# Four graph layers in one kernel: the last layer's head reordered, masks later, plain copies as GpSimd sums, x in quarters

### What is the reference?

```python
def _L0_gnn_ref(x, adjacency_mask, Wq, Wk, Wv, Wo, bo):   # layers 0 and 3, HEADS = 4
    q = split_heads(x @ Wq)
    k = split_heads(x @ Wk)
    v = split_heads(x @ Wv)
    sim = jnp.einsum('bhid,bhjd->bhij', q, k) * scale
    sim = jnp.where(adjacency_mask[:, None, :, :], sim, neg)
    attn = jax.nn.softmax(sim, axis=-1)
    out = jnp.einsum('bhij,bhjd->bhid', attn, v)
    ...
    return out @ Wo + bo

# layer 1: the same with 8 heads, a norm with gamma and beta of its own ahead, and the diagonal added to the mask

def _L2_gnn_ref(h, adj, W, bW, attn, A_w, fc_w, g1_w, g2_w, gbias):
    Wh = jnp.einsum('bni,hoi->bhno', h, W) + bW[None, :, None, :]
    e = jnp.einsum('bhno,hop->bhnp', Wh, attn)
    scores = jnp.einsum('bhnp,bhmp->bhnm', e, Wh)
    A_mat = jnp.tanh(jnp.where(adj[:, None, :, :], scores, 0.0))
    hp = jax.nn.relu(jnp.einsum('bhnm,bhmo->bhno', A_mat, Wh))
    cat = jnp.transpose(hp, (0, 2, 1, 3)).reshape(hp.shape[0], hp.shape[2], -1)
    ha = cat @ A_w.T
    hf = h @ fc_w.T
    coeff = jax.nn.sigmoid(hf @ g1_w.T + ha @ g2_w.T + gbias)
    return hf * coeff + ha * (1.0 - coeff)

# x is (16, 512, 256) float32, adj (16, 512, 512) bool; four times:
h = jnp.maximum(_layernorm(x, axis=-1), 0.0)
x = x + layer(h, adj, ...)
```

### What does the change do?

- x of the first graph comes in four transfers, one of each row tile; weights, adj and the second graph's x follow in another order. Statistics wait for each quarter, and TensorE's transposes of the normed rows wait for each tile.
- The warm-up of 48 transposes is split: 32 at once, 16 after the first quarter of x, 8 after the reciprocal root. Three refills of 16 in slots 0 and 1 of the last layer are gone.
- In layer 0 the second graph's h chunks are no longer waited for by the first head's transposes; they take other banks, and VectorE's part is in slot 0.
- In the last layer the second graph's norm is in slot 0 and 1 and its h chunks are in slot 1 (before: ahead of slot 0, and in slot 0). Its first mask is made after the gated layer's last `ha_full`, its second in slot 0.
- In the gated layer the plain copy `hf_full` is not taken from PSUM by VectorE but is the sum of high and low part, made by GpSimd. `side_work` has a fifth point at the end of a slot, and the chunks h, hf, gate stand at other points.

```diff
--- before.py
+++ after.py
@@ -70,9 +70,9 @@
 
     staged_in, hi_made, lo_made = sems
 
-    def stage(sync):
+    def stage(sync, only=None):
         for n, (moves, _, _, _) in enumerate(loads):
-            for to, source in moves:
+            for to, source in moves if only in (None, n) else ():
                 sync.dma_start(to, source).then_inc(staged_in[n], 16)
 
     def make_hi(act, n):
@@ -122,7 +122,7 @@
     OT_RING = max(PAIRS_OF) + 1
     LATER_PIECES, LATER_QKV = 16, 12
     EMPTY = (2, 0)
-    WARM_UP, REFILL = 48, 16
+    WARM_UP, REFILL = (32, 16, 8), 16
 
 
     def layer_of(n):
@@ -157,7 +157,7 @@
     NORM_AT = {s + 1: n + BATCHES for s, n in Y_AT.items() if n + BATCHES < ALL_BATCHES}
     H_AT = {s + 1: n for s, n in NORM_AT.items()}
     if not sources:
-        H_AT[0] = 1
+        H_AT[1] = 1
 
     REFILL_AT = {SLOT[START[BATCHES - 1]] + 1, SLOT[START[BATCHES]] - 1} if later else set()
     H_SLOT = {n: s for s, n in H_AT.items()}
@@ -217,7 +217,7 @@
         n = NUMBER[chunk]
         kind, batch, part = chunk
         if n < len(BEFORE):
-            return n % BEFORE_BANKS
+            return n % BEFORE_BANKS if n < 6 or not sources else (0, 3, 2)[n - 6]
         if kind == "y" and batch == ALL_BATCHES - 1 and part == 1:
             return TAIL_BANK
         if kind == "q" and KQ_AT[batch][0] == KQ_AT[batch][1]:
@@ -302,7 +302,7 @@
     later_lo = sem("later_lo")
     weights_hi = sem("weights_hi")
     weights_lo = [sem(f"weights_lo{n}") for n in range(3)]
-    x_loaded = [sem(f"x_loaded{i}") for i in range(BATCHES)]
+    x_loaded = [sem(f"x_loaded{i}") for i in range(RT + 1)]
     stored = sem("stored")
     mask_blank = sem("mask_blank")
     mask_ready = sem("mask_ready")
@@ -469,11 +469,14 @@
         free(sync)
         if sources:
             x, adj = (source.rearrange(rows, p=P) for source in sources)
-            for b in range(BATCHES):
-                sync.dma_start(res[:, b], x[b]).then_inc(x_loaded[b], 16)
-                if b == 0:
-                    stage(sync)
-                sync.dma_start(adj_sb[:, b], adj[b]).then_inc(common.adj_loaded[b], 16)
+            for q in range(RT):
+                sync.dma_start(res[:, 0, q], x[0][:, q]).then_inc(x_loaded[q], 16)
+            stage(sync, QK)
+            sync.dma_start(adj_sb[:, 0], adj[0]).then_inc(common.adj_loaded[0], 16)
+            sync.dma_start(res[:, 1], x[1]).then_inc(x_loaded[RT], 16)
+            stage(sync, V)
+            stage(sync, W_OUT)
+            sync.dma_start(adj_sb[:, 1], adj[1]).then_inc(common.adj_loaded[1], 16)
         else:
             stage(sync)
 
@@ -554,7 +557,7 @@
             if own_norm(n):
                 pool.wait_ge(centred, own_through(n))
             else:
-                pool.wait_ge(normed_done, n + 1)
+                pool.wait_ge(normed_done, RT * (n + 1))
             nc.gpsimd.tensor_tensor(
                 res[:, n % BATCHES], res[:, n % BATCHES],
                 bias_row[:, layer_of(n)].unsqueeze(1).to_broadcast([P, RT, DIM]), ALU.add,
@@ -587,8 +590,12 @@
                 output_lo(pool, nc.gpsimd, done)
             if now is not None and now % 2 == 0 and now // 2 + 1 in START:
                 residual(BATCH_OF[now // 2])
+            if s == 0 and before:
+                reciprocal_root(1)
             if ahead is not None:
                 normalise(ahead // 2, ahead % 2, 1)
+            if s == 0 and before:
+                first_mask(1)
             if s in NORM_AT:
                 reciprocal_root(NORM_AT[s])
             if s in MASK_AT:
@@ -608,8 +615,8 @@
         def begin(step):
             if step == 0:
                 reciprocal_root(0)
-                for n in range(BATCHES):
-                    first_mask(n)
+            else:
+                first_mask(0)
 
         def rest(follow):
             if sources:
@@ -623,8 +630,6 @@
                     normalise(0, group, a)
             if sources:
                 first_mask(1)
-            if before:
-                reciprocal_root(1)
             for s in range(LAST):
                 slot(s, follow)
 
@@ -773,6 +778,9 @@
         def norm_means(n, again, rows_):
 
             for q in range(RT):
+                if sources and n == 0:
+
+                    dve.wait_ge(x_loaded[q], 16)
                 step = nc.vector.bn_stats(stats[:, q], rows_[:, q])
             step.then_inc(stats_done, 1)
 
@@ -785,8 +793,10 @@
             if n >= BATCHES:
 
                 dve.wait_ge(front_read, through("y", n - BATCHES, 1))
+            elif sources and n > 0:
+                dve.wait_ge(x_loaded[RT], 16)
             elif sources:
-                dve.wait_ge(x_loaded[n], 16)
+                pass
             else:
                 before.rows_added(dve, n)
             if n > 0:
@@ -812,9 +822,8 @@
                 dve.wait_ge(front_done, through("h", n - 1, 1))
             rows_ = normed_x if own_norm(n) else res[:, n % BATCHES]
             for q in range(RT):
-                step = nc.vector.tensor_scalar(normed_x[:, q], rows_[:, q], mean_var[own_norm(n)][:, q, 0:1],
-                                               rstd[:, q:q + 1], ALU.subtract, ALU.mult)
-            step.then_inc(normed_done, 1)
+                nc.vector.tensor_scalar(normed_x[:, q], rows_[:, q], mean_var[own_norm(n)][:, q, 0:1],
+                                        rstd[:, q:q + 1], ALU.subtract, ALU.mult).then_inc(normed_done, 1)
 
         def front(chunk):
             kind, n, part = chunk
@@ -896,6 +905,8 @@
 
             if ahead is not None and not late:
                 next_masks()
+            if s == 0 and sources:
+                recip(0, 1, 1)
             if done is not None:
                 output_lo(dve, nc.vector, done)
             if s in H_AT and before:
@@ -906,6 +917,11 @@
             pT_rest(head, 1)
             if s in H_AT and sources:
                 norm_last(H_AT[s])
+            if s == 0 and sources:
+                for chunk in BEFORE[7:]:
+                    front(chunk)
+            if s == 0 and before:
+                norm_first(1)
             for chunk in early_chunks(s):
                 front(chunk)
             if ahead is not None and not late:
@@ -953,7 +969,6 @@
                 recip(0, 1, 1)
                 for chunk in STEPS[5]:
                     front(chunk)
-                norm_first(1)
             else:
                 for n in range(4):
                     mask_scores(0, step - 3, n)
@@ -977,10 +992,7 @@
                 for a in range(2):
                     recip(0, 0, a)
                 begin(4)
-                recip(0, 1, 1)
                 for chunk in BEFORE[6:7]:
-                    front(chunk)
-                for chunk in BEFORE[7:]:
                     front(chunk)
             for s in range(LAST):
                 slot(s, follow)
@@ -994,8 +1006,11 @@
             _, n, part = chunk
             if part == 0:
 
-                pe.wait_ge(normed_done, n + 1)
+                pe.wait_ge(normed_done, RT * n + 1)
             for q in range(RT):
+                if part == 0 and q > 0:
+
+                    pe.wait_ge(normed_done, RT * n + q + 1)
                 mm = nc.tensor.transpose(bank(chunk)[:, q * P:(q + 1) * P], normed_x[:, q, part * P:(part + 1) * P], ident[:])
             return mm
 
@@ -1131,7 +1146,7 @@
                 pe.wait_ge(probs_ready, 4 * h + 4 + 2 * (1 - h % 2))
                 if h == 0:
 
-                    pe.wait_ge(front_read, len(BEFORE))
+                    pe.wait_ge(front_read, through("v", 0, 0))
             i = RT * h + t
             if at_the_end(h) and t >= BANKS:
 
@@ -1161,6 +1176,9 @@
                 elif h > 0:
 
                     pe.wait_ge(oT_copied, h)
+                else:
+
+                    pe.wait_ge(front_read, len(BEFORE))
 
             for i in (HI, LO):
 
@@ -1176,9 +1194,6 @@
 
                 pe.wait_ge(front_read, bank_read(OWN_BANK, s))
                 keep_busy(rows_ps, REFILL)
-            if s == 1 and before:
-
-                keep_busy(oT_ps, REFILL)
             if ahead is not None and s not in LATE_SCORES:
                 scores(ahead // 2, ahead % 2, s)
             transpose(head, 0)
@@ -1188,10 +1203,7 @@
             if s == 0 and before:
 
                 before.rows_added(pe, BATCHES - 1)
-                keep_busy(oT_ps, REFILL)
             for chunk in early_chunks(s) + late_chunks(s):
-                if s == 0 and before and chunk[0] == "h" and chunk[2] == 0:
-                    keep_busy(oT_ps, REFILL)
                 front(chunk, s)
             if follow is not None and s >= FOLLOW:
                 follow.pe(pe, 2 * (s - FOLLOW))
@@ -1230,7 +1242,13 @@
         def rest(follow):
             if before is None:
                 pe.wait_ge(common.ident_made, 2)
-                keep_busy(rows_ps, WARM_UP)
+                keep_busy(rows_ps, WARM_UP[0])
+
+                pe.wait_ge(x_loaded[0], 16)
```

(40 more changed lines are left out.)

### Where does the old version spend its time?

How to read it: one execution, slowest core, us unless ns; L and a number is a source line. 1 busy time by engine, 2 the same in 40 slices (tenths; PEclk the granted TensorE clock), 3 DMA queues, 4 the chain that set the end, 5 groups by cost and what they waited for, 6 DMA issues and landing times.

```text
span 545.9 us, 7966 instructions; the slowest of 8 cores (539.4 to 545.9 us)
## 1 busy us (share of the span) xinstructions
PE 489.4 (90%) x2856; PEld 398.8 (73%) x2856; DVE 359.3 (66%) x788; ACT 340.3 (62%) x708; POOL 254.0 (47%) x276
## 2 busy tenths in 40 slices
PE   6978885998889999968899989999999989799795
PEld 6755674877667778747788868888787867678685
DVE  3785689668988886886546555553354565968853
ACT  2578766686789985977355454554434435569863
POOL 1486458362855632564426414436343344536340
PEclk9899999999999999998899999999999989999989
DMA  7101100000000000140140000000000020000011
GB/s 192 41 4 56 38 20 20 1 2 1 0 2 0 2 1 2 29 165 0 40 136 0 1 1 1 0 1 0 1 1 1 1 78 0 11 1 1 2 40 39
DMA packets 12679, 12.70 MB, mean 23 GB/s; under 512 B 1632, under 2 KB 10976, under 8 KB 12640
## 3 DMA queue, kind: packets, MB, share of 16 engines
q1 hardware_dynamic: 12640, 12.20, 7.6%
HBM read 11.14 MB, written 1.05 MB: 22 GB/s over the span
## 4 chain that ended last, share of the span: by engine, by line
PE 47%; ACT 23%; DVE 18%; issue 6%; POOL 4%; DMA 1%; SPq 0%; DVEq 0%; POOLq 0%; ACTq 0%
ACT L_probs L688 10%; PE L_front_ps L1597 9%; PE L_scores_ps L1597 7%; PE L_hp_ps L1987 6%; ACT L_pT L703 5%; DVE L_probs L865 4%; PE L_ha_ps L2011 4%; PE L_oT_ps L1168 3%; PE L_scores_ps L1064 3%; DVE L_pT L881 3%; PE L_pT_ps L1147 2%; PE L_scores_ps L1120 2%; PE L_scores_ps L1019 2%; DVE L_normed_x L815 1%; PE L_rows_ps L1064 1%
## 5 line engine op out<-in xcount | busy, mean ns | idle before, releaser
L568 POOL TENSOR_SCALAR L_probs<-L_probs,L_row_recip 128x512 f32<-128x512 f32 x128 | 87.2, 695 | 110.4 <-DVE L_row_recip L874 110.1
L688 ACT ACTIVATE L_probs<-L_probs,L_row_shift 128x512 f32<-128x512 f32 x128 | 91.7, 717 | 47.1 <-DVE L_row_shift L865 47.1
L881 DVE TENSOR_TENSOR L_pT<-L_pT_ps,L_pT 128x512 fp32r<-128x512 f32 x126 | 83.0, 684 | 13.6 <-ACT L_pT L703 12.6
L1147 PE MATMUL L_pT_ps<-ident,L_probs 128*128 128x128 f32 x504 | 71.9, 281 | 20.5 <-DVE L_pT L881 15.3
L1810 POOL TENSOR_TENSOR L_a<-L_a_full,L_a 128x512 fp32r<-128x512 f32 x32 | 41.5, 1301 | 101.5 <-ACT L_a_full L1843 101.4
L865 DVE CUSTOM_DVE_ANT_0 L_probs<-L_scores_ps,L_mask 128x512 f32<-128x512 f32 x128 | 80.8, 684 | 7.6 <-PE L_scores_ps L1120 7.6
L1147 PEld LDWEIGHTS L_pT_ps<-ident,L_probs 128*128 128x128 f32 x504 | 55.5, 142 | 41.1 <-DVE L_pT L881 19.9
L1168 PE MATMUL L_oT_ps<-L_pT,L_v_sb 128*128 128x512 f32 x248 | 73.6, 419 | 3.6 <-ACT L_oT_part L672 3.5
L703 ACT ACTIVATE L_pT<-L_pT_ps 128x512 fp32r<-128x512 f32 x126 | 70.8, 595 | 6.3 <-PE L_pT_ps L1147 5.7
L1840 ACT ACTIVATE L_a<-L_a_full 128x512 fp32r<-128x512 f32 x32 | 20.3, 633 | 61.4 <-DVE L_a_full L1913 61.4
L1120 PE MATMUL L_scores_ps<-L_kT,L_qT 64*128 64x512 f32 x384 | 54.0, 410 | 3.5 <-DVE L_row_shift L865 1.5
(11 more groups left out here) (186 smaller groups left out, 858.9 us busy)
## 6 DMA issues: line engine op xcount, KB each, us to landing
L_first_stage<-L_qkv SPq DMA_DIRECT2D x6, 256.0 KB, 4.9
L_later_stage<-L_qkv SPq DMA_DIRECT2D x12, 128.0 KB, 2.3
res<-x SPq DMA_DIRECT2D x2, 512.0 KB, 8.4
L_w_stage<-L_W_cols SPq DMA_DIRECT2D x2, 512.0 KB, 6.4
L_attn_stage<-L_attn_t SPq DMA_DIRECT2D x4, 256.0 KB, 3.9
L_mix_stage<-L_A_w_t SPq DMA_DIRECT2D x4, 256.0 KB, 4.8
out<-res SPq DMA_DIRECT2D x4, 256.0 KB, 2.2
L_first_stage<-L_Wo SPq DMA_DIRECT2D x2, 256.0 KB, 6.2
```

Of the source, the lines that this page charges most:

```text
L568: nc.gpsimd.tensor_scalar(part, part, row_recip[:, h % 4, q:q + 1], 1.0, ALU.mult, ALU.mult,).then_inc(probs_ready, 1)
L688: nc.scalar.activation(part, part, ACT.Exp, bias=row_shift[:, h % 4, q:q + 1], scale=-1.0, accum_out=row_sum[:, h % 4, q:q + 1],).then_inc ...
L881: nc.vector.tensor_tensor(pT[LO][:, i % RING], pT_bank(h, t), exact(pT[HI][:, i % RING]), ALU.subtract).then_inc(pT_lo, 1)
L1147: mm = nc.tensor.transpose(pT_bank(h, t)[:, q * P:(q + 1) * P], probs[:, h % 4, q, t * P:(t + 1) * P], ident[:])
```

### How fast was the old version?

| what | value |
|---|---|
| time, median of 3 runs | 547.8 us (547.2 to 564.33) |
| profiled execution, its own time | 547.63 us |
| its span (slowest core) | 545.9 us |
| busy: PE, DVE, ACT, POOL | 489.4, 359.3, 340.3, 254.0 us |
| granted clock, 0 to 20 us | 0.83 |
| granted clock, 440 to 460 us | 0.91 |
| granted clock, 460 to 500 us | 1.00 |
| PE busy, 300 to 320 and 320 to 340 us (gated layer) | 20.00 and 17.66 of 20 us |
| a key product of 6 matmuls, at 14.49 and at 19.14 us | 2.90 and 1.52 us |
| a mix product of 12 matmuls, at 330.12 and at 446.03 us | 2.72 and 3.96 us on the chain |
| L815, normalising 4 tiles, at 441.59 and at 474.46 us | 2.82 and 1.38 us |

### What happened to the run time?

Change in run time: -2.2%.

The kernel after takes 535.21 us (median of 4 runs, 533.92 to 535.55) against 547.5 us for the kernel before, measured beside it: 12.3 us less, ratio 0.9775 with a 95% interval of 0.9751 to 0.9798. The forecast was 538.3 us with a range of 533.5 to 543.5 us. One of the four executions of the kernel before took 564.33 us, in the slower state into which single executions of any of these kernels fall, and is left out of the ratio.

What follows compares the result with a forecast made beforehand. One chain of dependent steps bounds the first 20 us and the last layer's start; TensorE, nearly always busy, the gated layer. Gains of 4, 1.5 and 4 us, 9.5 us in all, take 547.8 to 538.3 us, range 533.5 to 543.5.

Steps and rivals of the forecast that it cites:

- 4 us at the start: Start of layer 0: quarter transfers, warm clock and h chunks off the path, 4 us for all, allowing for ScalarE's exponentials.
- 1.5 us in the gated layer: Gated layer: TensorE's wait for the plain copy at 326 us, 0.6 us, plus a few waits touched by chunk order.
- 4 us at the start of the last layer: Start of the last layer: normalising and start by quarters 2 us, clock 1 us, slot 0 2 us less, 1 us lost.
- 3 us at the join of the two layers: Start of last layer: normed_x without masks beside it and start by quarters 2 us; clock for the mix product 1 us.
- 1 us net in its first slots: Last layer, slot 0: second norm behind the masks saves 2 us; keys and queries just before their scores lose 1 us.
- The clock term: Start of layer 0: split warm-up keeps TensorE busy up to the transposes, giving back about 2 us over three products.
- The term of 1.5 us: Start of layer 0: quarter transfers and transposes by quarter take three of four 0.35 us steps off twice, 1.5 us at best.
- Taking the h chunks off the path: Start of layer 0: the second batch's h chunks leave the path ahead of head 0, 1.2 us of VectorE.
- a risk, that ScalarE gives part of it back: Start of layer 0: ScalarE's exponentials may take back part of the gain, so 4 us counted; no separate size given.
- the plain copy (0.6 us): Gated layer: TensorE waits at 326 us for the plain copy, 0.6 us.
- The GpSimd sums: Gated layer: the sums cost 1.3 us each where GpSimd is half idle; no loss of time was counted.
- the rival of the forecast: Last layer, slots 0 to 2: clock falls without refills, keys stall, late masks hold VectorE; about 551 us, no separate chance.

### Why was the prediction right, and where its terms missed?

The kernel before took 547.5 us, the kernel after 535.21 us, ratio 0.9775 (0.9751 to 0.9798). The forecast was 538.3 us, 9.5 us less, made of 4 us at the start, 1.5 us in the gated layer and 4 us at the start of the last layer (3 us at the join of the two layers, 1 us net in its first slots). The direction, the range and the three places were right; 12.3 us came off, 2.8 us more than the sum. The forecast held a change within 2% for twice as likely (0.66) as the 2.25% that came (0.32).

The main cause is TensorE's lost waits and half-speed stretches, at three places worth 3.8, 4.0 and 4.0 us, measured as distances between the same instructions on all eight cores; the two largest single pieces are the order of the chunks in the gated layer (put back alone it costs 3.0 us) and the later mask conversions at the join with the last layer (made early again they cost 3.05 us there). A further 1.1 us of the difference is scatter, as kernels that do not differ in that stretch show. No engine's own work shrank by more than 6.4 us (PE busy 489.4 us to 483.0 us on the slowest core, most of it 40 filler transposes fewer, of which 16 took 1.9 us). That the sum came within 3 us is partly luck: the gated layer was priced at well under half, while the quarters of x and the wait by tiles, priced at 1.5 us at the start, gave less there, and the weights of the last layer came 1 us later, which no term had.

**The start: 4 us forecast; 2.6 us in the median core, 5.8 us on the slowest.** The forecast said that a cold clock made the first key product 2.90 us long (2 us over three products), that a split warm-up would cure this, that quarter transfers and transposes by tile would save 1.5 us, and that the second graph's h chunks would leave the first head's path (1.2 us). The clock term is right in its mechanism, but it is not a property of the kernel, as the profile of the slowest core alone made it look: only three cores had lost the clock, those on which x had landed at 6.3 to 7.1 us instead of 4.3 to 4.5 us and the warm-up had ended more than 2 us before the rows were ready. The first exponential moved by 4.0 us on the slowest core (22.80 to 18.79 us) and by 0.85 us in the median. The warm-up split is one of two cures: with x in one transfer and the split kept, the clock was 1.00 on all cores, even where x came at 8.0 us; with x in quarters and 48 transposes at once it was 1.00 too, and the first exponential came 0.52 us earlier. Whether the wait by tiles alone would do is not tested. The term of 1.5 us was mis-sized (its own steps, three of 0.35 us twice, make 2.1 us): on the four cores whose x had come early the first exponential was at 17.92 to 18.55 us before and on all cores at 17.85 to 18.79 us after, so nothing was won there. The last quarter of x arrives later than the whole of x did on these cores, and the split warm-up itself holds the transposes up by half a microsecond; what the quarters do is bring the late cores level with the early ones. Taking the h chunks off the path gave 1.76 us on every core, against the 1.2 us forecast: VectorE's two low parts, and the reciprocal and stall ahead of the value chunk beside them. What I called a risk, that ScalarE gives part of it back, didn't happen; the distance from there to layer 1 stayed at 70.3 us. A step that the forecast left out is the wait by tiles in layer 1, where normalising four tiles takes 3.0 us beside GpSimd work: on core 3 three of four tiles' transposes were done inside these 3 us, and the stretch around it is 1.01 us shorter on all cores, in every kernel run that kept the wait by tiles. No run took that wait away, so this rests on the traces.

**The gated layer: 1.5 us forecast, 3.97 us measured.** This is the term that missed. The forecast priced the plain copy (0.6 us) and guessed the rest of the waits at 0.9 us, with the remark that TensorE is nearly always busy there. That guess is the term that was mis-sized: it measured 3.0 us. The copies are worth about what was said: with them put back alone the stretch from the third to the fourth head of the first graph took 24.47 us instead of 23.91 us. The order of the chunks is worth twice the whole term: with it put back alone that stretch took 25.75 us, two later ones 0.58 and 0.60 us more, and the kernel 537.96 us. The GpSimd sums, priced at nothing because GpSimd is half idle, do have a price: they stand ahead of the last layer's reciprocal root, which ends 1.8 us later than before. Five chunks in a row on two PSUM banks made TensorE wait 0.76 us and 1.57 us for VectorE; the page showed it, as 17.66 us busy of 20 us between 320 and 340 us, beside 20.00 us in the neighbouring stretch. The 2.3 us missing from that stretch were the estimate to make.

**The join: 3 us forecast, 2.34 us measured, as 3.4 us won and 1.0 us lost.** The forecast gave 2 us to the normalising (2.75 us beside GpSimd's mask conversion, 1.4 us without) together with the start by tiles, and 1 us to the clock behind the hole. On all eight cores normalising fell from 2.82 us to 1.38 us, 1.4 us won. The way from there to the first exponential was 15.6 us before on six cores with the lower clock, 14.04 us on two that kept it, and 13.65 us after on all: 1.6 us by the clock and 0.4 us beside it, which fits the start by tiles but was not tested alone. What no term had is that normalising starts 1.0 us later: the weights' transfer is issued 0.7 us earlier, but ScalarE starts on the weights 5.1 us and not 3.4 us after the issue. With the masks made early again and the wait by tiles kept, four tiles took 2.82 us, the clock behind fell on seven of eight cores (0.58 over four microseconds of one), the mix product took up to 4.59 us instead of 2.99 us, and the distance grew by 3.05 us. So the masks carry 3 of the 3.4 us, half by VectorE and half by the clock.

The slowing is that of VectorE's normalising: 0.35 us a tile alone; beside GpSimd's conversion the second and the third tile took 1.14 and 1.12 us each, where the two conversions took 1.14 and 1.08 us. The Trainium skill, page "SBUF — State Buffer", section "Who interferes with whom", has VectorE's second pair of ports and GpSimd's as one shared pair, which an instruction such as VectorE's `tensor_scalar` in its two-port mode or one of GpSimd's holds for its whole length while the other waits. The trace agrees: each of these two tiles lasts as long as one conversion, and the fourth, behind the last one, takes its 0.4 us again.

Why the weights take longer isn't settled: with VectorE's copies back ScalarE started on them 4.3 us after the issue in the median, and no run isolates it. A quicker transfer would win little by itself: with the warm-up in one piece five cores had these weights a microsecond earlier, and normalising began at 18.8 to 18.9 us all the same (18.76 us after), since it then waited for the reciprocal root behind GpSimd's sums, which ended at 18.7 to 18.9 us there.

**Slot 0 and after: 2 us gained and 1 us lost forecast; 1.70 us gained and 0.4 us lost measured**, on five cores. The gain is the second graph's statistics (1.39 and 0.38 us), which stood ahead of slot 0's masking in VectorE's list. On the other three another 1.4 us were lost between slots 0 and 2: TensorE's clock fell to the lower level, 0.50 in single microseconds, behind a hole of 1.47 us ahead of the second graph's h chunks. This was the rival of the forecast (no refills, the clock falls, the late mask holds VectorE up), told there as a way to 551 us; it is real, and cost 1.4 us on three cores, no more. With 16 refill transposes at that place all eight cores stayed at 1.00 and took 19.33 to 19.35 us for the stretch, and the kernel took 534.11 us. The late mask has its part in it: beside it the second norm took 1.79 us instead of 1.38 us. With the masks early again the stretch took 18.94 us on all cores, the hole was 1.05 us and no core lost its clock.

### What carries over to other kernels?

A stretch in which TensorE is busy 88% beside neighbours at 100% was here a sum of waits that could be won whole: look there for chunks in a row on few PSUM banks and put another product between them. Look at all cores before pricing a start: a hole may cost the clock on three cores of eight, and the time is that of the slowest. Take GpSimd's large conversions off the moment when VectorE is the one on the path: here they were hardly slower for it themselves (2.19 us against 2.06 us), while VectorE took twice as long and TensorE's clock fell behind the hole. And look at what is moved to an idle engine for what stands behind it in that engine's list: two sums on a half idle GpSimd moved a reciprocal root by 1.8 us.

### What did the runs show of the hardware?

- The same transfer of x, 512 KB, issued at 0.79 us, was used at 4.3 to 4.5 us on half of the cores and at 6.3 to 7.1 us on the other half, in one run of one kernel; in another kernel with the same transfer at 4.3 to 4.4 us and 6.4 to 8.0 us. In four transfers of 128 KB, with the other transfers in a new order, the last quarter was used from 5.9 to 7.0 us on all cores.
- At the start waits of 3.16, 2.92 and 2.27 us behind the warm-up lost the clock and one of 1.51 us did not; two waits of 1.3 us, with 16 transposes between them, did not either. In slot 1, with other idle time around it, a hole of 1.47 us lost it on 18 of 40 cores in five kernels (0.50 in single microseconds), with the same instructions on all, at a price of 1.4 us; a hole of 1.05 us lost it on none of eight, and the one of 1.47 us filled with 16 transposes on none of eight.
- VectorE's normalising of 128x256 tiles took 0.35 us each alone; beside GpSimd's conversion of a mask from uint8 to bf16 four tiles took 2.83 us instead of 1.38 us, the middle two 1.14 and 1.12 us. The conversion, 2 x 1.03 us, was hardly slower (2.19 us against 2.06 us for two).
